# A graph attention layer: a wait of the last scatter, the place of one subtraction, and the tables of the first steps

**Profile.** One profiled execution on the slowest core, in us unless ns is written; L12 is line 12 of the kernel. 1 busy time (PEld: TensorE's weight loads), 2 busy tenths in 40 slices (PEclk: granted clock), 3 DMA queues, 4 the chain that ended last, 5 costly groups with the idle time before them and its releaser, 6 DMA issues.

```text
span 886.6 us, 17675 instructions
## 1 busy us (share of the span) xinstructions
PE 843.5 (95%) x6415; PEld 797.7 (90%) x6415; DVE 792.4 (89%) x1839; ACT 542.5 (61%) x1166; POOL 603.1 (68%) x508
## 2 busy tenths in 40 slices
PE   1899999999999999999999999999999999999992
PEld 0789999999999999999999999999999999999981
DVE  4698889989999899899999998998999989989972
ACT  1556766666666666666666666666666666666610
POOL 5645547777777677676777777777767777777554
PEclk9999999999999999999999999999999999999997
DMA  6345555565666666666667667676677666666553
GB/s 205 119 154 196 194 163 182 171 208 186 182 200 191 184 193 184 206 191 184 204 198 185 191 191 207 188 198 199 193 188 193 203 188 193 212 187 191 137 96 46
DMA packets 74323, 161.34 MB, mean 182 GB/s; under 512 B 14057, under 2 KB 39772, under 8 KB 74236
## 3 DMA queue, kind: packets, MB, share of 16 engines
q1 hardware_dynamic: 44186, 109.74, 38.1%
q0 software_dynamic: 28352, 48.89, 24.0%
q10 hardware_dynamic: 1698, 1.58, 0.6%
HBM read 98.29 MB, written 64.30 MB: 183 GB/s over the span
## 4 chain that ended last, share of the span: by engine, by line
PE 88%; DVE 4%; DMA 2%; issue 2%; POOL 2%; ACT 1%; ACTq 0%; POOLq 0%; DVEq 0%
PE ps_y L1167 20%; PE ps_y L1172 10%; PE ps_kv L1182 10%; PE ps_hT L1155 10%; PE ps_y L1174 5%; PE ps_kv L1204 5%; PE ps_kv L1187 5%; PE ps_q L1182 5%; PE ps_hT_edge L1127 5%; PE ps_sums L1213 4%; PE ps_q L1187 3%; PE ps_kv L1207 2%; PE ps_e L1145 2%; DMA e_in<-in_edge_attr,tile_rows 2%; PE ps_q L1192 1%
## 5 line engine op out<-in xcount | busy, mean ns | idle before, releaser
L522 POOL DMA_INDIRECT x_edge<-in_x,tile_rows x196 | 206.5, 1054 | 178.7 <-PE ps_e L1145 125.5
L651 ACT ACTIVATE normed<-x_in,shift,rstd 128x256 f32<-128x256 f32 x391 | 221.6, 592 | 0.0
L1167 PE MATMUL ps_y<-w_qs_high,hT_high 128*128 128x256 f32 (+1 forms) x782 | 218.5, 302 | 0.0
L1167 PE MATMUL ps_y<-w_qs_low,hT_high 128*128 128x256 f32 (+1 forms) x782 | 202.4, 281 | 0.0
L536 POOL DMA_INDIRECT out_rows<-final,tile_rows x98 | 160.3, 1636 | 34.3 <-issue 20.7
L872 DVE TENSOR_TENSOR hT_low<-ps_hT,hT_high 128x512 fp32r<-128x512 f32 x196 | 133.7, 682 | 31.9 <-ACT hT_high L671 30.6
L1172 PE MATMUL ps_y<-w_qs_high,hT_low 128*128 128x256 f32 (+1 forms) x782 | 155.4, 280 | 0.0
L514 POOL TENSOR_TENSOR rstd<-var_eps,minus_half 128x6 f32<-128x6 f32 x98 | 132.9, 1357 | 29.5 <-DVE var_eps L894 24.5
L1167 PEld LDWEIGHTS ps_y<-w_qs_high,hT_high 128*128 128x128 f32 (+1 forms) x782 | 147.7, 189 | 0.0
L1167 PEld LDWEIGHTS ps_y<-w_qs_low,hT_high 128*128 128x128 f32 (+1 forms) x782 | 147.7, 189 | 0.0
L909 DVE TENSOR_TENSOR x_in<-ps_y,x_in 128x512 f32<-128x512 f32 x196 | 133.2, 679 | 15.4 <-PE ps_y L1174 15.1
(11 more groups left out here) (161 smaller groups left out, 1790.2 us busy)
## 6 DMA issues: line engine op xcount, KB each, us to landing
x_in<-in_x SPq DMA_DIRECT2D x97, 512.0 KB, 6.0
out_rows<-x_in SPq DMA_DIRECT2D x97, 512.0 KB, 3.1
dst_row<-dst_table SPq DMA_DIRECT2D x98, 64.0 KB, 5.0
x_edge<-in_x,tile_rows POOLq DMA_INDIRECT x196, 5.4
e_in<-in_edge_attr,tile_rows POOLq DMA_INDIRECT x98, 4.8
out_rows<-final,tile_rows POOLq DMA_INDIRECT x98
final<-dst_table SPq DMA_DIRECT2D x7, 56.0 KB
x_in<-in_x SPq DMA_DIRECT2D x1, 336.0 KB, 5.9
```

The lines of the kernel that those rows point to most:

```text
L522: pool.indirect_dma_start(out=to, out_offset=None, in_=table[:, :], in_offset=bass.IndirectOffsetOnAxis(ap=tile_rows[:, n, k:k + 1], axis= ...
L651: done = act.activation(normed[0:p, j, :], x_in[n % XR][0:p, j, :], ACT.Relu, scale=rstd[r][0:p, 2 + j:3 + j], bias=shift[r][0:p, 2 + j:3 ...
L1167: pe.matmul(at, hT[pair][:, k, c, 0:p], w_qs[part][:, c, D:2 * D], start=c == 0 and part == 0, stop=False)
```

**Old kernel.**

| what | value |
|---|---|
| median of 3 runs (lowest, highest) | 889.0 us (888.22, 889.07) |
| profiled execution, its own time | 888.36 us |
| its span in the profile | 886.6 us |
| PE busy | 843.5 us (95%) |
| DVE busy | 792.4 us (89%) |
| ACT busy | 542.5 us (61%) |
| POOL busy | 603.1 us (68%) |
| chain that ended last | PE 88%, DVE 4%, DMA 2%, issue 2%, POOL 2%, ACT 1% |

**Reference program.**

```python
# x 50000 x 256, 12500 edges sorted by dst, 8 heads of 32
def gnn(x, src, dst, edge_attr):
    h = relu(layernorm(x))
    q, k, v = h @ Wq + bq, h @ Wk + bk, h @ Wv + bv      # by head
    e = edge_attr @ We
    alpha = sum(q[dst] * (k[src] + e), -1) / sqrt(32)
    amax = segment_max(alpha, dst)
    ex = exp(alpha - amax[dst])
    alpha = ex / segment_sum(ex, dst)[dst]
    out = segment_sum((v[src] + e) * alpha, dst)
    return x + out + h @ Ws + bs
```

**Change tried.** Four things change. The wait for all row scatters moves from before the fix-up scatter to behind it. In the prologue the low part of the first edge rows is subtracted before the second statistics. The table of all breaks, its clearing and ScalarE's copy of each group's part go; VectorE subtracts each group's breaks into `brk` in the step with n % 7 == 4. The late tables are built in steps 1, 3 and 4 in place of 0, 2 and 3, with TensorE's parts of them moved by one step.

```diff
-        breaks = sb("breaks", [GH, GROUPS, P + 1], BF16)
...
-            pool.memset(breaks[:, :, :], 0.0).then_inc(s_const, 1)
+            pool.memset(brk[:, :], 0.0).then_inc(s_const, 1)
...
                 scatter(m, TILES)
             pool.wait_ge(s_late, 1)
             some_late = pool.value_load(late[P - 1:P, 0:1], min_val=0, max_val=1)
-            pool.wait_ge(s_scattered, 16 * TILES)
             pool.wait_ge(s_fix, 2)
             pool.wait_ge(s_fixed, 1)
             pool.indirect_dma_start(
                 out=out[:, :], out_offset=bass.IndirectOffsetOnAxis(ap=fix_rows[:, 0:1], axis=0),
                 in_=fixed, in_offset=None, bounds_check=N - 1, oob_is_err=False, compute_op=ALU.add).then_inc(s_fix_out, 16)
+            pool.wait_ge(s_scattered, 16 * TILES)
             pool.wait_ge(s_fix_out, 16)
...
                 act.activation(alphaT[:, :], ps_alphaT, ACT.Copy).then_inc(s_alphaT_sb, 1)
-                act.wait_ge(s_break, 1)
-                act.activation(brk[:, :], breaks[:, b, :], ACT.Copy).then_inc(s_brk, 1)
...
             def late_tables(n):
-                if n == 0:
+                if n == 1:
                     keys_of_tiles()
-                if n == 1:
-                    breaks_of_groups()
-                if n == 2:
+                if n == 3:
                     scatter_tables()
-                if n == 3:
+                if n == 4:
                     end_tables()
...
-            def breaks_of_groups():
-                dve.wait_ge(s_by_group, 16 * GT)
-                dve.wait_ge(s_const, 5)
-                dve.tensor_tensor(breaks[:, :, 1:P], by_group[:, :, 0:P - 1], by_group[:, :, 1:P],
-                                  ALU.subtract).then_inc(s_break, 1)
+            def breaks_of_group(b):
+                if b == 0:
+                    dve.wait_ge(s_by_group, 16 * GT)
+                    dve.wait_ge(s_const, 5)
+                dve.tensor_tensor(brk[:, 1:P], by_group[:, b, 0:P - 1], by_group[:, b, 1:P],
+                                  ALU.subtract).then_inc(s_brk, 1)
...
                 late_tables(n)
+                if n % GT == 4:
+                    breaks_of_group(n // GT)
...
             shifts(0)
+            low_of_hT(0)
             edge_statistics(1)
             node_statistics(1)
-            low_of_hT(0)
             shifts(1)
...
-                if n == 3:
+                if n == 4:
                     pe.wait_ge(s_same_next, 5)
-                if n == 4:
+                if n == 5:
                     pe.wait_ge(s_end_keys_read, 1)
...
-                if n == 2:
+                if n == 3:
                     turn_spans()
-                if n == 3:
+                if n == 4:
                     spread_ends()
```

More of the change, by code:

```diff
@@ L323, in build @@
         s_by_group = sem("dst_by_group_loaded")
-        s_break = sem("breaks_ready")
         s_spans = sem("spans_ready")
```

**Outcome.** Run time stayed within half a per cent, down by 0.26%.

The changed kernel took 886.62 us (median of 8 runs, 885.21 to 889.58) against 888.96 us before (8 runs, 888.22 to 890.04). The ratio is 0.9974 with a 95% interval of 0.9962 to 0.9986: faster by 2.3 us, between 1.2 and 3.4 us.

What follows compares the result with a forecast made beforehand. The prediction took TensorE, busy 95% of the span, as the limit, so only the first four steps and the tail could gain: 2.3 + 0.35 + 1.0 = 3.65 us of 889.0, giving 885.4 us, range 883.9 to 887.3.

Steps and rivals of the forecast that it cites:

- the tail: End of the kernel: without the wait the fix-up scatter can start at 875.4, not 877.72; gain 2.3 us.
- the first steps: First four steps: TensorE's three waits for the edge rows' low part shrink; gains 0.35 us and 1.0 us.
- The rival: Tail: fix-up writes queue behind last scatters; with TensorE held up early, 889.7 us; within 0.2% 0.11, slower 0.02.
- The first product's earlier start: Prologue: TensorE goes 1.4 us earlier, but later statistics and a PSUM bank leave only 0.35 us.
- the third term of the sum: Steps 1 to 4: lighter VectorE steps 1 and 2, 0.8 of 1.8 us given back; gain 1.0 us.
- The middle: 70 to 850 us: TensorE hardly waits, so ScalarE's 14 dropped copies and VectorE's 14 small subtractions move nothing.

**Why the prediction was right about the tail and wrong about the first steps.**

The forecast was 885.4 us from 889.0 us, a gain of 3.65 us; measured were 886.62 us from 888.96 us, 2.3 us (1.2 to 3.4). The time lies in the forecast range of 883.9 to 887.3 us, but one of the three terms of the sum, 1.0 us for the lighter steps, was not there. The main cause of the measured gain is the moved wait: put alone into the kernel before, it gave 886.72 us against 889.03 us, 2.3 us by the medians and 2.0 us (1.2 to 2.8) by the ratio. Everything else together, with the wait in its old place, gave 889.19 us against 889.03 us, ratio 1.0004 (0.9995 to 1.0013), nothing.

**The tail was forecast as 2.3 us and gave about 2 us.** The mechanism was right. The fix-up scatter, the last transfer of the kernel, had waited for the last row scatter to land; without that it should start about 0.86 us behind its own data, at 875.4. It started at 875.79, because the data themselves were ready at 874.85 and not 874.56, and 0.94 us lay between. In the one profile of each the start moved by 1.93 us and the span by 1.7 us. From the last edge transposes to the end of the span it was 43.8 to 44.1 us in the four profiled kernels with the wait in its old place and 41.7 to 42.3 us in the four with it moved, 1.9 us less on average. So the full agreement of the medians with the forecast, 2.3 us, is in part luck. The rival, that its writes would queue behind the row scatters, is seen as 0.1 to 0.2 us at most: from the start of the fix-up scatter to the end it was 8.83 to 8.92 us with the old wait and 8.95 to 9.11 us without.

**The first product's earlier start was forecast as worth 0.35 us, not 1.4 us.** The low part of the first edge rows is now subtracted ahead of the second statistics, so that TensorE's first product can start earlier. The mechanism held: VectorE does the second statistics later, ScalarE follows, the PSUM bank of the node transposes is freed later, and a wait of 1.7 us appeared where 1.4 us had gone. With the low part moved alone the next transposes of node rows came 14.12 us behind the first statistics and not 14.25 us, so 0.13 us were left of 1.4 us, and the time was 888.54 us against 889.03 us, ratio 0.9998 (0.9989 to 1.0007): no change. What the sum lacked is a cost one step on: the keys table (the first of the late index tables, 1.3 us of VectorE) in step 0, hidden before, then took 0.5 us from the edge transposes of tile 1 to those of tile 2 (8.46 against 7.95 us). The change itself escaped that only by moving the keys to step 1, where they cost 0.5 us too (8.41 us against some 7.95 us for the interval behind a step without tables).

**The step that failed is the third term of the sum, the late tables moved to steps 1, 3 and 4: "step 1 gets 1.3 us of keys, step 2 nothing, step 3 the scatter tables, step 4 end tables ...; I give back 0.8 us of the 1.8 us there. Gain 1.0 us".** The size of what is given back was wrong. The 1.8 us were not worked out from rows: the two heavy steps, 9.10 and 9.09 us against 7.95 us for the one ahead of them, held 2.3 us. Of these, by the traces, 1.9 us were given back and not 0.8 us: 0.46 us by the keys in step 1 (8.41 against 7.95 us), 1.1 us by the 1.7 us of scatter tables in step 3 (9.09 against 8.00 us from tile 4 to tile 5) and 0.35 us by the 1.55 us of end tables and breaks in step 4 (8.24 against 7.89 us). The scatter tables cost the same 1.1 us in step 3 as they had in step 2; moving them moved the cost. Left from tile 1 to tile 7 were 0.47 us (49.92 to 49.45), and only the removal of the 2.00 us of breaks from one step had paid. With the tables put back into their old steps and all else as changed, the same stretch took 49.27 us and the ratio was 0.9978 (0.9969 to 0.9987), the same as with the tables moved: moving them was worth nothing.

That the load of a step is the cause was shown by cutting the same tables finer, so that no step from step 2 on held over about 1.1 us of them. The interval from tile 4 to tile 5 then took 8.20 us and not 9.09 us. With the wait in its old place that kernel took 887.03 us against 889.21 us before, ratio 0.9981 (0.9972 to 0.999), where the tables as the change places them, with the old wait too, gave 1.0004 (0.9995 to 1.0013). Tile 1 to tile 7 took 48.21 us, 1.7 us less than before. So a lead of the first steps does reach the end when it is this large; the changed kernel had too little of one. With the moved wait as well it took 885.56 us, ratio 0.9969 (0.9958 to 0.998), near the time that was forecast for the change.

**The middle was forecast as still, and was.** The 14 copies that ScalarE lost (540.9 against 542.5 us busy) and the 14 subtractions that VectorE got (0.27 us each) left no wait of TensorE that counts: from 110 to 850 us its waits are 0.6 us in both profiles. Together they are more VectorE work than the one operation that they replace, 3.8 us against 2.0 us. The Trainium skill, page "VectorE: DVE Perf Modes", section "The TRN2 errata — SBUF-src ops pay a fixed extra latency per instruction", gives (N + 151) / 0.96 ns for an fp32 add of two tensors with N elements per partition. Taken for these subtractions of 1778 and 127 elements, that is an estimate of 2.01 and 0.29 us, and the trace has 2.00 and 0.27 us.

What stays open: in the trace of the kernel with all but the moved wait, tile 1 to tile 7 took 0.45 us less than before (49.47 against 49.92 us); by its times it gained nothing. Its profiled execution was the fastest of its 11, and the interval of its ratio reaches down to 0.4 us of gain, so 0.45 us is at the edge of what its times allow. The middle can't be read for it, since tile 7 to tile 97 took 755.36 to 756.59 us over the eight profiles. In two profiles, of the changed kernel and of the same with the wait put back, TensorE's granted clock was 0.50 (1.2 GHz) from 28 to 30 us, and in the other six it was 1.00; whether this costs these kernels anything wasn't settled either.

**What to carry to other kernels.**

A wait for a landing in front of a transfer that needs only its own data puts the round trip of the earlier transfer into the end of a kernel. Here both scatters add into the output, and the wait could move because they write different rows: the index tables keep a segment that spans tiles out of the row scatters. To price such a wait, read the last rows of the chain of waits: the gain is the time from the moment at which the transfer's own data are ready to the landing that it waits for (874.56 to 876.85 us here, 2.3 us), less what stands in its way then. In a pipeline whose limiting engine is fed by a helper engine, look at the load of each step of the helper against its slack, not at the sum: 1.7 us of extra work in one step cost 1.1 us in step 2 as in step 3, while 0.5 us of it put alone into a step cost nothing and 0.9 us cost 0.2 us. So work should be cut into pieces near or below the slack; moving a whole piece only moves its cost. The size alone doesn't give the price: 1.3 us of keys cost 0.5 us in step 1, and 1.3 us of end tables cost 0.1 to 0.2 us in step 3. When a wait is taken from the limiting engine by reordering its helper, follow the helper to the next buffer that it frees.

**What the runs showed of the hardware that was not expected.**

The start of the first statistics, set by the landing of the first gather of edge attributes, lay anywhere from 19.75 to 22.52 us in eight profiles, among them kernels with the same prologue up to there. This 2.8 us is more than the whole effect of the change, so single executions can't be compared by their spans; the stretch from tile 1 to tile 7 agreed within 0.1 us between kernels with the same first steps (49.92 and 49.83 us; 49.45 and 49.47 us; 48.19 and 48.21 us). The long stretch from tile 7 to tile 97 didn't: it took 756.21 and 755.36 us in two kernels with the same code there.

TensorE's granted clock in the tail differed between executions of the same code there. In the kernel before it was whole (window, its length, PE busy, then the other engines, granted clock, DMA share, GB/s):

```profile
868.00:870.00 2.00, 2.00 (x18) 1.98 (x19) 0.13 (x1) 0.00 (x0) 1.70 (x2) 1.00 0.74 92
```

In the kernel after it was at its lower level, 1.2 GHz, behind the same idle time of about 2 us that ended near 866.95:

```profile
868.00:870.00 2.00, 2.00 (x11) 1.65 (x10) 0.38 (x1) 0.00 (x0) 1.70 (x2) 0.50 0.78 98
```

All seven profiles of the other kernels show a mean of 0.81 from 866 to 875 us, the one of the kernel before 1.00. The two segment sums that took 0.70 us together in the kernel before took 0.96 us there. This could be most of the 0.29 us by which the fix-up's data came late; no run isolates it, and the kernel with only the low part moved, at a mean of 0.81, had these data as early behind the last edge transposes as the kernel before at 1.00 (31.89 and 31.97 us).
